# Attention on half of the rows: four row blocks compute half of their second score block, and four column sums replace it

**Trace summary.** How to read it: one execution, slowest core, us unless ns; L and a number is a source line. 1 busy time by engine, 2 the same in 40 slices (tenths; PEclk the granted TensorE clock), 3 DMA queues, 4 the chain that set the end, 5 groups by cost and what they waited for, 6 DMA issues and landing times.

```text
span 2027.9 us, 26474 instructions; the slowest of 8 cores (2024.2 to 2027.9 us)
## 1 busy us (share of the span) xinstructions
PE 1979.3 (98%) x10057; PEld 918.7 (45%) x10256; DVE 702.3 (35%) x902; ACT 652.3 (32%) x1197; POOL 93.3 (5%) x177
## 2 busy tenths in 40 slices
PE   5999999999999999999999999999999999999998
PEld 4444444444444444444444444444444444444444
DVE  4455429888889952111111111111111002030303
ACT  3444479999999910010010010010010000000001
POOL 1000000000000010000000000000000000000000
PEclk9999999999999999999999999999999999999999
DMA  9944330122221351222122122122122326262622
GB/s 206 169 118 111 87 94 12 42 53 53 53 53 43 73 94 49 97 83 80 66 83 83 63 84 83 63 84 83 63 83 83 125 73 187 73 182 78 176 73 73
DMA packets 108876, 179.18 MB, mean 88 GB/s; under 512 B 63824, under 2 KB 76624, under 8 KB 98256
## 3 DMA queue, kind: packets, MB, share of 16 engines
q0 software_dynamic: 31648, 119.55, 19.6%
q1 hardware_dynamic: 75952, 57.68, 11.2%
q10 hardware_dynamic: 1152, 0.23, 0.1%
HBM read 115.57 MB, written 12.58 MB: 63 GB/s over the span
## 4 chain that ended last, share of the span: by engine, by line
PE 95%; ACT 2%; DMA 1%; issue 1%; DVE 0%; SPq 0%; DVEq 0%; ACTq 0%; POOLq 0%
PE PS L459 18%; PE PS L463 18%; PE PS L479 16%; PE PS L296 11%; PE PS L376 8%; PE PS L335 7%; PE PS L440 5%; PE PS L493 5%; PE PS L307 5%; ACT E L882 1%; PE PS L402 1%; PE PS L262 1%; DMA wgu_first<-wgu_in 1%; DMA x_t<-x_in 1%; PE PS L361 0%
## 5 line engine op out<-in xcount | busy, mean ns | idle before, releaser
L459 PE MATMUL PS<-xnT_lo,wgu 128*128 128x512 bf16 x1662 | 380.9, 379 | 1.8
L463 PE MATMUL PS<-xnT_lo,wgu 128*128 128x512 bf16 x1662 | 380.9, 379 | 1.8
L633 DVE SCALAR_TENSOR_TENSOR E<-f_bc,rS,E 128x1024 bf16<-128x1024 f32 x256 | 312.5, 1279 | 1.7
L738 DVE SCALAR_TENSOR_TENSOR fuse_d<-PS,suv,silu_t 128x512 bf16<-128x512 f32 x106 | 79.6, 751 | 651.7 <-ACT silu_t L899 651.7
L882 ACT ACTIVATE E<-PS,shift 128x1024 bf16<-128x1024 f32 x256 | 284.7, 1123 | 4.5 <-PE PS L376 0.9
L899 ACT ACTIVATE silu_t<-PS,sgv 128x512 f32<-128x512 f32 x106 | 72.8, 687 | 651.8 <-PE PS L463 626.9
L479 PE MATMUL PS<-wdb,fuse_d 128*128 128x512 bf16 x1222 | 273.4, 379 | 1.4
L463 PEld LDWEIGHTS PS<-xnT_lo,wgu 128*128 128x128 bf16 x1696 | 166.0, 98 | 200.1
L459 PEld LDWEIGHTS PS<-xnT_lo,wgu 128*128 128x128 bf16 x1696 | 165.9, 98 | 200.1
L376 PE MATMUL PS<-rnT,rnTq 128*128 128x512 bf16 x737 | 221.3, 378 | 9.1 <-ACT E L882 3.2
L479 PEld LDWEIGHTS PS<-wdb,fuse_d 128*128 128x128 bf16 x1248 | 122.0, 98 | 147.3
(11 more groups left out here) (93 smaller groups left out, 1204.3 us busy)
## 6 DMA issues: line engine op xcount, KB each, us to landing
wgu<-wgu_in POOLq DMA_DIRECT2D x64, 1024.0 KB, 4.9
wdb<-wd_in POOLq DMA_DIRECT2D x64, 512.0 KB, 3.5
x_t<-x_in SPq DMA_DIRECT2D x15, 1024.0 KB, 5.9
whT<-wt_in POOLq DMA_DIRECT2D x8, 1024.0 KB, 23.0
xr_t<-x_in SPq DMA_DIRECT2D x32, 256.0 KB, 6.8
out<-outs_t SPq DMA_DIRECT2D x31, 256.0 KB, 4.6
ws<-ws_in POOLq DMA_DIRECT2D x18, 256.0 KB, 11.0
s_dram<-s_stage SPq DMA_DIRECT2D x8, 512.0 KB, 2.6
```

Of the source, the lines that this page charges most:

```text
L459: t.matmul(PS[:, pg:pg + 512], w[:, 0, k, :], xnT_lo[:, k, 512 * half:512 * (half + 1)], start=(k == 0), stop=(k == 15))
L463: mm = t.matmul(PS[:, pg + 512:pg + 1024], w[:, 1, k, :], xnT_lo[:, k, 512 * half:512 * (half + 1)], start=(k == 0), stop=(k == 15))
L633: v.scalar_tensor_tensor(E[:, e_slot(h, row), :], f_bc[:, :], rS[h % 2][:, rb:rb + 1], E[:, e_slot(h, row), :], ALU.add, ALU.mult).then_in ...
L738: v.scalar_tensor_tensor(fuse_at(blk)[:, 512 * half:512 * (half + 1)], PS[:, pu:pu + 512], suv[:, blk:blk + 1], silu_t[u % 2][:, :], ALU.m ...
```

**Old kernel.**

| | before |
|---|---|
| time, median of 3 | 2030.42 us |
| profiled execution: its own time | 2029.43 us |
| profiled execution: span of the slowest core | 2027.9 us |
| busy over the span: TensorE, ScalarE, VectorE | 98%, 32%, 35% |
| busy in 500 to 600 us (attention): TensorE, ScalarE, VectorE | 98.0, 99.4, 91.6 us of 100 |
| exponentials started in 340 to 700 us | 315, so 27.4 us for a head of 24 |
| granted TensorE clock in attention | 1.00 |

**Computes.**

```python
xn = layernorm(x)                                    # x: (4, 2048, 2048)
w  = (xn @ W.T).reshape(B, T, 16, 128).transpose(0, 2, 1, 3)
q, k, v = rms_norm(w, g1), rms_norm(w, g2), rms_norm(w, g3)
att = einsum('bhid,bhjd->bhij', q, k) / sqrt(128)
score = softmax(att, axis=-1) + softmax(att, axis=-2)
s = einsum('bhij,bhjd->bihd', score, v).reshape(B, T, C) @ W
g = silu(ffn(xn))                                    # int8 weights, silu(gate) * up, down
out = x + s * g
```

**Modification.** For row blocks 12 to 15 the odd slot computes columns 12 to 15 only. The odd slots of row blocks 8 to 11 compute columns 12 to 15 first and then 8 to 11, and their exponentials go to a new bf16 buffer, `XS`, where those of columns 12 to 15 stay; each next block overwrites the other half. TensorE sums the columns of the kept 4x4 blocks with 16 more one-column matmuls in slot 17, and the sums that stood there move to later slots. VectorE adds the four sums to those of rows 12 to 15. `XS` takes the room of `fuse_b`, so blocks of the feed-forward part and one block of the last attention weight change places, and the last product takes that weight block late instead of first.

```diff
+        def column_blocks(s):
+            rb, first = slot_of(s)
+            if not first:
+                return (0, 4)
+            return (12, 8) if rb < 12 else (12,)
...
-        SUMS = {17: (0,), 18: (1, 2), 19: (3,), 20: (4,), 21: (5, 6), 22: (7,)}
+        SUMS = {17: (8, 9, 10, 11), 18: (0, 1), 19: (2,), 20: (3, 4), 21: (5,), 22: (6, 7)}
...
-        WS_ORDER = tuple(range(1, 16)) + (0,)
+        WS_ORDER = tuple(range(2, 15)) + (1, 15, 0)
...
                     elif e <= 17:
+                        t.wait_ge(sem["cs_kept"], e - 2)
                         t.wait_ge(sem["cs_copied"], e - 2)
...
-                    rb, first = slot_of(s)
-                    for n in range(2):
+                    rb = slot_of(s)[0]
+                    for n, cb in enumerate(column_blocks(s)):
                         mm = t.matmul(
                             PS[:, 1024 * (s % 2) + 512 * n:1024 * (s % 2) + 512 * (n + 1)],
-                            rnTq[h % 2][:, rb, :],
-                            rnT[h % 2][:, first + 4 * n:first + 4 * (n + 1), :],
+                            rnTq[h % 2][:, rb, :], rnT[h % 2][:, cb:cb + 4, :],
                             start=True, stop=True)
...
-                        for row in range(8):
-                            mm = t.matmul(PS[:, 2048 + jb:2049 + jb],
-                                          E[:, e_slot(h, row), 128 * jb:128 * (jb + 1)],
-                                          ones_c[:, :], start=(row == 0), stop=(row == 7))
+                        if jb < 8:
+                            parts = [E[:, e_slot(h, row), 128 * jb:128 * (jb + 1)]
+                                     for row in range(8)]
+                        else:
+                            parts = [XS[:, 512 * row + 128 * (jb - 8):512 * row + 128 * (jb - 7)]
+                                     for row in range(4)]
+                        for i, part in enumerate(parts):
+                            mm = t.matmul(PS[:, 2048 + jb:2049 + jb], part, ones_c[:, :],
+                                          start=(i == 0), stop=(i == len(parts) - 1))
...
-                v.tensor_copy(S2[h % 2][:, 0:8], PS[:, 2048:2056]).then_inc(sem["cs_copied"], 1)
+                v.tensor_copy(S2[h % 2][:, 0:8], PS[:, 2048:2056]).then_inc(sem["cs_kept"], 1)
+                v.tensor_tensor(S2[h % 2][:, 12:16], PS[:, 2056:2060], S2[h % 2][:, 12:16],
+                                ALU.add).then_inc(sem["cs_copied"], 1)
...
                     if first:
-                        dst, total = scores, S2[h % 2][:, rb:rb + 1]
+                        total = S2[h % 2][:, rb:rb + 1]
+                        if h >= 1 and sl == 1:
+                            s.wait_ge(sem["cs_done"], h)
+                        if rb < 12:
+                            dst = XS[:, 512 * (rb - 8):512 * (rb - 8) + 1024]
+                        else:
+                            scores = PS[:, 1024 * (sl % 2):1024 * (sl % 2) + 512]
+                            dst = scores
```

More of the change, by code:

```diff
@@ L29 @@
     "rnT_in0", "rnT_in1", "rnTq_set", "att_done", "exp_done",
-    "cs_done", "cs_copied", "s_all", "rs_set", "sel_set", "f_high", "f_set", "f_turned", "frow_set", "f_spread", "fbc_set", "z_set", "y_done", "y_set",
+    "cs_done", "cs_kept", "cs_copied", "s_all", "rs_set", "sel_set", "f_high", "f_set", "f_turned", "frow_set", "f_spread", "fbc_set", "z_set", "y_done", "y_set",
     "early_gate", "early_up", "early_tanh", "early_gated", "early_fused",
@@ L66, in build @@
     fuse_a = sb("fuse_a", [128, 4, 1024], BF16, 192 * KB)
-    fuse_b = sb("fuse_b", [128, 2, 1024], BF16, 203 * KB)
+    fuse_b = sb("fuse_b", [128, 2, 1024], BF16, 202 * KB + 864)
+    XS = sb("XS", [128, 2560], BF16, 202 * KB + 864)
     fuse_c = sb("fuse_c", [128, 2, 1024], BF16, 156 * KB)
@@ L103, in build @@
     Sc = sb("Sc", [128, 16], F32, sml + 448)
-    rS = [sb(f"rS{i}", [128, 16], F32, sml + o) for i, o in enumerate((512, 2880))]
-    f_hl = sb("f_hl", [128, 16], BF16, sml + 2944)
+    rS = [sb(f"rS{i}", [128, 16], F32, sml + o) for i, o in enumerate((512, 2432))]
+    f_hl = sb("f_hl", [128, 16], BF16, sml + 2304)
     shift = sb("shift", [128, 2], F32, sml + 576)
@@ L115, in build @@
     hsg = sb("hsg", [128, 16], F32, sml + 2816)
-    hgu = sb("hgu", [128, 16], F32, sml + 2976)
+    hgu = sb("hgu", [128, 16], F32, sml + 2560)
     frow = sb("frow", [16, 128], BF16, sml + 1792)
@@ L208, in fuse_at @@
             if blk < 6:
-                return fuse_b[:, blk - 4, :]
-            if blk < 8:
-                return fuse_c[:, blk - 6, :]
+                return fuse_c[:, blk - 4, :]
             if blk == 10:
                 return fuse_e[:, :]
-            return fuse_d[:, {8: 1, 9: 3, 11: 0, 12: 2}.get(blk, blk - 9), :]
+            if blk == 63:
+                return fuse_b[:, 0, :]
+            return fuse_d[:, {6: 5, 7: 7, 8: 1, 9: 3, 11: 0, 12: 2, 13: 4, 14: 6}.get(blk, blk - 7), :]
         def early_bank(e):
@@ L224, in down_bank @@
             return 512 * ((rt + 4) % 8)
-        WS_ORDER = tuple(range(1, 16)) + (0,)
+        WS_ORDER = tuple(range(2, 15)) + (1, 15, 0)
         def ws_half(fc, half):
-            if 1 <= fc < 7 or fc == 15:
+            if fc == 1:
+                return fuse_b[:, half, :]
+            if 2 <= fc < 7 or fc == 15:
                 return rn[:, 2 * min(fc, 7) + half, 1024:2048]
@@ L326, in early_matmul @@
                     elif e <= 17:
+                        t.wait_ge(sem["cs_kept"], e - 2)
                         t.wait_ge(sem["cs_copied"], e - 2)
                     elif e == 19:
+                        t.wait_ge(sem["cs_kept"], NH)
                         t.wait_ge(sem["cs_copied"], NH)
@@ L442, in pe @@
                             lhsT, ws_half(fc, n // 2)[:, 512 * (n % 2):512 * (n % 2 + 1)],
-                            start=(fc == 1), stop=(fc == 0))
+                            start=(fc == WS_ORDER[0]), stop=(fc == 0))
                     if fc == 0:
@@ L603, in row_sums @@
                 v.wait_ge(sem["exp_done"], SLOTS * (h + 1))
+                v.wait_ge(sem["cs_kept"], h + 1)
                 v.wait_ge(sem["cs_copied"], h + 1)
@@ L734, in dve @@
                 v.wait_ge(sem["silu_set"], u - LATE + 1)
-                if u == 82:
+                if u == 78:
                     v.wait_ge(s_st[0], 64)
@@ L1017, in pool @@
                 g.wait_ge(sem["y_set"], 2 * i + 2)
-                if i >= 1:
+                if i >= 2:
                     load_ws(i)
@@ L1029, in pool @@
             load_ws(10)
+            g.wait_ge(sem["cs_done"], NH)
+            load_ws(1)
             g.wait_ge(sem["y_done"], NH - 1)
```

**Estimate beforehand.** TensorE or ScalarE binds by slot: 0.86 us a head saved, about 0.2 given back, leaving 0.65, about 10 us over 15 heads; head 0 gives 0.4, VectorE loses a little. 2030.4 less 9.4 is 2021 us, range 2016 to 2028.

**After the run.** The edit hardly moved the run time (-0.19%).

| | before | changed |
|---|---|---|
| time, median | 2030.51 us | 2026.57 us |
| ratio to before, 95% interval | | 0.9981 (0.9974 to 0.9989) |
| profiled execution: its own time | 2029.43 us | 2026.81 us |
| profiled execution: span of the slowest core | 2027.9 us | 2025.3 us |
| mean of 15 heads | 27.58 us | 27.36 us |

The change is 3.9 us faster (0.19%, interval 0.11 to 0.26%).

What follows compares the result with a forecast made beforehand.

Steps and rivals of the forecast that it cites:

- One matmul costs 0.21 us of pace, so four of them save 0.86 us a head: Attention slots 9, 11, 13, 15: one score matmul fewer on TensorE in each, 0.21 us apiece, 0.86 us a head.
- the shorter exponentials off the path: Slots 9, 11, 13, 15: ScalarE saves about 0.5 us in each, but already follows TensorE there, so no gain counted.
- The 16 added one-column matmuls cost 0.2 us in slot 17 and nothing in later slots: TensorE, slots 17 to 22: 0.4 us of added matmuls fall into slack, except slot 17, which gives back about 0.2 us.
- From slot 17 on ScalarE binds: End of each attention head: ScalarE sets the pace from slot 17; TensorE sat idle 0.34 us until an exponential ended.
- The 0.34 us of idle time: From slot 17 on: TensorE read as idle 0.34 us until an exponential ended, taken to show ScalarE binds.
- VectorE limits more than that; about 1 us is the most that a head can lose: VectorE's shrinkable waits, 0.53 and 0.65 us a head, less a new operation of about 0.2, cap savings near 1 us.
- the small loss that was put down to VectorE: Attention heads: a little of the 0.65 us a head saving was expected to be lost at VectorE; no size given.
- Head 0 and the rest: Head 0, bound by TensorE, gives some 0.4 us; feed-forward part unchanged; last product's new order may cost half a microsecond.

**Why the forecast gain was more than twice the measured one.**

The forecast was 2021 us, 9.4 us faster; measured were 2026.57 us, 3.9 us faster. The main cause of the gain is the one that was forecast: TensorE no longer does four score matmuls a head. With these four put back and all else of the change kept, the kernel took 2034.45 us, 3.9 us slower than before. That the exponentials of the same slots are half as long gives next to nothing by itself: ScalarE's idle time before its full-length exponentials grew from 4.5 to 23.5 us, nearly all of it for scores. The main cause of the shortfall is that only one of the four saved matmuls was worth its full 0.21 us: one met a wait for ScalarE's tanh, and two met the round trip of the two score buffers. The steps:

**One matmul costs 0.21 us of pace, so four of them save 0.86 us a head.** This is the term that failed. The sum took the price of a matmul on TensorE and paid it out in all four slots, as if a slot stayed bound by TensorE after TensorE had become faster there. From the exponential of slot 8 to that of slot 17 a head lost 0.50 us and not 0.86. (By the starts of the scores it is 0.45 us, since slot 17's exponential starts 0.04 us sooner after its scores.) Slot 11 gave its 0.21. The other three did not:

- Slot 9 gave nothing. From its scores to those of slot 10 it was 1.40 us before and after. Scores alternate between two buffers, so slot 10 must wait for slot 8's exponential, and that one comes late because ScalarE does a tanh for the feed-forward part between the exponentials of slots 7 and 8 (1.66 us from start to start instead of 1.09). Before, six matmuls, 1.29 us, filled most of this time, and it hardly showed. With the tanh put after slot 9 it was 1.08 us from slot 9 to slot 10, and the kernel took 2022.39 us, with 0.32 us less a head.
- Slots 13 and 15 gave about 0.12 each. From slot 12 to 14 the scores went from 2.16 us (507.45 to 509.61) to 2.04, and not to the 1.94 of nine matmuls. The 2.04 is the round trip of one score buffer in the timeline: scores 0.59, then 0.10 until the exponential starts, the exponential 1.11, and 0.24 until the next scores start in that buffer. With one more matmul taken out of slot 13 it was still 2.04 us, TensorE waited 0.15 us for ScalarE before slot 14's scores, and the kernel took 2027.30 us. The Trainium skill, in Perfetto Trace Analysis, section Optimization Strategy, says that the same gap repeating on the engine that should be saturated can mean that SBUF or PSUM has no room for the next tile, and names the buffer count; the trace agrees, with these 0.15 us. A third score buffer was not tried: in the kernel the scores, the early gates with the sums, and the products share out all 4096 columns of its PSUM tensor. Half of the odd buffer, 512 columns, now stands empty in slots 9, 11, 13 and 15; no run used it.

In slots 13 and 15 the forecast also left the shorter exponentials off the path. They give nothing alone, but five long ones at 1.09 us would take 5.45 us from slot 12 to 17, where the changed kernel took 5.19: the 0.12 us needed both.

**The 16 added one-column matmuls cost 0.2 us in slot 17 and nothing in later slots.** Right. The gap from slot 17 to 18 went from 1.21 to 1.45 us. With eight of the 16 matmuls moved out of slot 17 it was 1.26, and the kernel took 2023.8 us. In slots 18 to 22 ScalarE is the slower engine, and 16 such matmuls in a slot did not lengthen it.

**From slot 17 on ScalarE binds.** Right from slot 18 on: the gaps there stay at 1.08 to 1.11 us in all the kernels but one, where a gap of 1.18 followed a matmul added to slot 18. Between slots 17 and 18 it is TensorE's sums that bind, before as after. The 0.34 us of idle time that the forecast read is too long, since the first of the two score records is missing in that row: less the 0.21 us of one matmul, about 0.13 us was idle.

**VectorE limits more than that; about 1 us is the most that a head can lose.** It did not limit this change: VectorE still waited 0.47 us for the sums, and as long for the last exponential. With eight one-column matmuls and the tanh both moved, the head was 26.86 us, 0.72 less than before, the kernel took 2018.46 us, and these two waits were as good as gone. Before they were 0.53 and 0.65 us; the head's 0.72, the new addition's 0.15 and a new wait of 0.30 us for the moved tanh make up 1.17. So the estimate of the slack was of the right size, but the small loss that was put down to VectorE came from the two score buffers.

**Head 0 and the rest.** Head 0 gave 0.5 us (0.4 forecast). The time after attention is the same to 0.1 us, where half a microsecond was allowed for the new order of the last product.

The sum with the measured terms: 0.50 less 0.24 is 0.26 us a head by the medians of the gaps, 0.22 by the mean head; 15 heads give 3.3 us and head 0 gives 0.5, 3.8 of the 3.9 measured.

**What to carry to other kernels.**

Work taken off the engine that sets the pace is worth its full length only until the next limit in that very slot. Before adding it up over slots, work out for each the round trip of its buffers (write, hand over, read, hand over) and the latest operation in the other engine's queue, and count the saving down to the larger of these. Where two engines take turns as the slower one, put additions and one-off operations into the slots where their engine has time: here the same tanh and the same eight one-column matmuls, moved by a slot or two, were worth 0.50 us a head, more than twice what the change itself gave. What these moves are worth without the change was not measured.

**What the runs showed of the hardware.**

A halved exponential saves less than half. From start to start, back to back, ScalarE took 1.09 us for 1024 columns, and 0.67 us from a 512-column exponential to the tanh behind it (500.97 to 501.64): 0.42 us saved, where half would be 0.55. A one-column matmul with its own 128x128 weights takes 25 ns of pace: 16 took 0.54 us from the start of the first to the end of the last, one alone is listed with 0.163, so 15 steps took 0.38.
